# A second mixture-of-experts layer: from eight dense experts to routed slot tiles

### What does this kernel compute?

```python
def _L1_ffn_ref(x, router, experts_gate, experts_up, experts_down, shared_gate, shared_up, shared_down):
    TOP_K = 2
    NUM_EXPERTS = 8
    b, s, h = x.shape
    shared_act = jax.nn.silu(jnp.einsum('bsh,hd->bsd', x, shared_gate))
    shared_up_out = jnp.einsum('bsh,hd->bsd', x, shared_up)
    shared_out = jnp.einsum('bsd,dh->bsh', shared_act * shared_up_out, shared_down)
    router_probs = jax.nn.softmax(jnp.einsum('bsh,he->bse', x, router), axis=-1)
    topk_probs, topk_idx = jax.lax.top_k(router_probs, TOP_K)
    coef = jnp.sum(jax.nn.one_hot(topk_idx, E, dtype=x.dtype) * topk_probs[..., None], axis=2)
...
    gate = jnp.einsum('th,ehd->etd', x_flat, experts_gate)
    up = jnp.einsum('th,ehd->etd', x_flat, experts_up)
    expert_out = jnp.einsum('etd,edh->eth', jax.nn.silu(gate) * up, experts_down)
    routed = jnp.einsum('eth,te->th', expert_out, coef)
    return routed.reshape(b, s, h) + shared_out
...
    xn = _layernorm(x, axis=-1)
    x = x + _L1_attn_ref(xn, ...) + _L1_ffn_ref(xn, ...)
```

### Which lines change?

In layer 1 the routed experts no longer run on all tokens. Each token's row is scattered to the two slots of its experts (72 tiles of 128 slots, 18 units of four tiles), each tile is computed with the weights of its own expert, fetched tile by tile, and after the last unit both results of a token are gathered, weighted and added to the output of the shared expert, which stays dense (16 units). Gate and up products of a routed unit become eight float32 products of 128 columns where there were two of 512. The slots are filled with zeros first, at the start of layer 0, where all the weights of layer 1 were loaded; now only the shared ones are.

```diff
+        self.S1 = -(-(2 * self.TILES + self.E1 - 1) // GT) * GT
...
-LATEST = {0: 0.86, 1: 1.0}
+LATEST = {0: 0.86, 1: 0.9}
...
-def expert_lanes1(S, put):
-    NE, done = S.E1 + S.KC, lambda *name: [name] if name[1] >= 0 else []
-    for x in range(S.G * NE):
-        c, e = divmod(x, NE)
-        opens = e == 0 and c > 1
-        if opens:
-            put("sp", "group", ("group", (c,)), 0.6, done("stored_ff", c - 2), ("group", c), lands=2.5)
+def expert_lanes1(S, put, slots):
+    NS, done = S.G * S.KC, lambda *name: [name] if name[1] >= 0 else []
+    for x in range(NS + slots // GT):
+        shared, r, (c, e) = x < NS, x - NS, divmod(x, S.KC)
+        before = S.KC * (S.G - 2 + r) + S.KC - 1 if r < 2 else x - 2
+        if not shared:
+            for i in range(GT):
+                put("sp", "fetch", ("fetch", (x, i)), 3.0, [("routed",)] + (done("down", x - 2, 1) if r >= 2 else []),
+                    ("fetch", x, i), lands=4.0)
+            put("sp", "slot", ("slot", (x,)), 0.6, [("scattered", S.TILES - 1)] + (done("turn_x", x - 2, S.KC - 1) if r >= 2 else []),
+                ("slot", x), lands=3.0)
+            for k in range(S.KC):
+                put("pe", "turn_x", ("turn_x", (x, k)), 0.45, [("up", before), ("slot", x)] if k == 0 else [],
+                    ("turn_x", x, k), frees=("x taken", x, k))
+                put("act", "x", ("turn_x", (x, k)), 0.6, [("turn_x", x, k)], ("x taken", x, k))
+            ready = [("x taken", x, S.KC - 1), ("fetch", x, GT - 1)]
+        else:
+            ready = []
+            if e == 0 and c > 1:
+                put("sp", "group", ("group", (c,)), 0.6, done("stored_ff", c - 2), ("group", c), lands=2.5)
+                ready = [("group", c)]
         for lane, frees in (("gate", "gated"), ("up", "upped")):
             for k in range(S.KC):
-                after = done("gate", x) if lane == "up" else done("group", c) if opens else []
+                after = done("gate", x) if lane == "up" else ready
                 put("pe", lane, (lane, (x, k)), 0.86, after if k == 0 else [], (lane, x) if k == S.KC - 1 else None,
                     frees=(frees, x) if k == 0 else None)
         put("act", "gate", ("gate", (x,)), 0.6, [("gate", x)] + done("gated", x - 2), ("tanh", x))
@@ -688,9 +707,23 @@
             for n in range(2):
                 put("pe", "down", ("down", (x, h, n)), 0.44, [("upped", x)] if n == 0 else [],
                     ("down", x, h) if n == 1 else None, frees=("added", x, h) if n == 0 else None)
-            put("dve", "down", ("down", (x, h)), 0.97, [("down", x, h)] + (done("stored_ff", c - 1) if e == 0 else []), ("added", x, h))
-        if e == NE - 1:
+            if shared:
+                put("dve", "down", ("down", (x, h)), 0.97, [("down", x, h)] + (done("stored_ff", c - 1) if e == 0 else []), ("added", x, h))
+            else:
+                put("act", "down", ("down", (x, h)), 0.6, [("down", x, h)] + (done("slot stored", x - 1, h) if r else []), ("added", x, h))
+                put("sp", "store_slot", ("store_slot", (x, h)), 0.5, [("added", x, h)], ("slot stored", x, h), lands=2.5)
+        if shared and e == S.KC - 1:
             put("sp", "group", ("store_ff", (c,)), 0.5, [("added", x, 1)], ("stored_ff", c), lands=2.5)
+
+
+def combine_lanes1(S, put, slots):
+    done = lambda name, n: [(name, n)] if n >= 0 else []
+    for t in range(S.TILES):
+        put("sp", "ff", ("ff", (t,)), 0.6, [("stored_ff", S.G - 1)] + done("stored_mix", t - 2), ("ff", t), lands=2.5)
+        put("pool", "gather", ("gather", (t,)), 2.6, [("slot stored", S.G * S.KC + slots // GT - 1, 1)] + done("mixed", t - 2),
+            ("gathered", t), lands=2.5)
+        put("dve", "mix", ("mix", (t,)), 1.0, [("gathered", t), ("ff", t)], ("mixed", t))
+        put("sp", "store_mix", ("store_mix", (t,)), 0.5, [("mixed", t)], ("stored_mix", t), lands=2.5)
...
-            expert_lanes1(S, self.put)
+            route_lanes(S, self.put)
+            expert_lanes1(S, self.put, S.S1)
+            combine_lanes1(S, self.put, S.S1)
...
-def load_experts1(sp, a, keep):
-
-    wg, wu, wd, w_in = (keep[name] for name in ("wg", "wu", "wd", "w_in1"))
-    E = a["L1_ffn_experts_gate"].shape[0]
-    for w, name, shared in ((wg, "L1_ffn_experts_gate", "L1_ffn_shared_gate"),
-                            (wu, "L1_ffn_experts_up", "L1_ffn_shared_up")):
-        for e in range(E):
-            sp.dma_start(w[:, :, e * P:(e + 1) * P], a[name][e].rearrange("(k p) f -> p k f", p=P)).then_inc(w_in, 16)
-        sp.dma_start(w[:, :, E * P:], a[shared].rearrange("(k p) f -> p k f", p=P)).then_inc(w_in, 16)
-    sp.dma_start(wd[:, 0:E, :], a["L1_ffn_experts_down"].rearrange("e p c -> p e c")).then_inc(w_in, 16)
-    sp.dma_start(wd[:, E:, :], a["L1_ffn_shared_down"].rearrange("(e p) c -> p e c", p=P)).then_inc(w_in, 16)
+def load_shared1(sp, a, keep):
+
+    w_in = keep["w_in1"]
+    sp.dma_start(keep["wg"][:], a["L1_ffn_shared_gate"].rearrange("(k p) f -> p k f", p=P)).then_inc(w_in, 16)
+    sp.dma_start(keep["wu"][:], a["L1_ffn_shared_up"].rearrange("(k p) f -> p k f", p=P)).then_inc(w_in, 16)
+    sp.dma_start(keep["wd"][:], a["L1_ffn_shared_down"].rearrange("(e p) c -> p e c", p=P)).then_inc(w_in, 16)
...
-                load_experts1(sp, a, keep)
+                load_shared1(sp, a, keep)
+                fill_slots(sp, d["xs1"], keep["zeros"], filled)
...
+                elif kind == "fetch" and not stack:
+                    x, i = args
+                    r = x - NS
+                    ring = r % 2
+                    if r == i == 0:
+                        sp.wait_ge(routed, 1)
+                    else:
+                        apart(sp, tick)
+                    if r >= 2 and i == 0:
+                        wait_full(sp, ("added", x - 2, 1))
+                        apart(sp, tick)
+                    e = sp.value_load(route.expert[0:1, GT * r + i:GT * r + i + 1], min_val=0, max_val=S.E1 - 1)
+                    sp.dma_start(eg[ring][:, i], a["L1_ffn_experts_gate"][bass.ds(e, 1)].rearrange("o (k p) f -> p (o k) f", p=P))\
+                        .then_inc(weights_in[ring], 16)
+                    sp.dma_start(eu[ring][:, i], a["L1_ffn_experts_up"][bass.ds(e, 1)].rearrange("o (k p) f -> p (o k) f", p=P))\
+                        .then_inc(weights_in[ring], 16)
+                    sp.dma_start(ed[ring][:, i], a["L1_ffn_experts_down"][bass.ds(e, 1)].rearrange("o p c -> p (o c)"))\
+                        .then_inc(weights_in[ring], 16)
+                elif kind == "slot" and not stack:
+                    x, = args
+                    r = x - NS
+                    if r == 0:
+                        for n in range(ROWS_RING):
+                            sp.wait_ge(scattered[n], scattered_base + 32 * (S.TILES // ROWS_RING))
+                            apart(sp, tick)
+                    if r >= 2:
+                        wait_full(sp, ("x taken", x - 2, KC - 1))
+                        apart(sp, tick)
+                    sp.dma_start(slot_x[r % 2][:], d["xs1"][GT * r * P:GT * (r + 1) * P, :].rearrange("(n p) c -> p n c", p=P))\
+                        .then_inc(slot_in[r % 2], 16)
+                elif kind == "store_slot" and not stack:
+                    x, h = args
+                    wait_freed(sp, ("added", x, h))
+                    apart(sp, tick)
+                    at = (GT * (x - NS) + 2 * h) * P
+                    sp.dma_start(d["ys1"][at:at + 2 * P, :].rearrange("(n p) c -> p n c", p=P), slot_y[h][:])\
+                        .then_inc(slot_stored[h], 16)
+                elif kind == "ff":
+                    t, = args
+                    if t == 0:
+                        sp.wait_ge(ff_stored, 16 * S.G)
+                        apart(sp, tick)
+                    if t >= 2:
+                        sp.wait_ge(mix_stored[t % 2], 16 * (t // 2))
+                        apart(sp, tick)
+                    sp.dma_start(ff_x[t % 2][:], d["ff1"][:, t, :]).then_inc(ff_in[t % 2], 16)
+                elif kind == "store_mix":
+                    t, = args
+                    sp.wait_ge(mixed, t + 1)
+                    apart(sp, tick)
+                    sp.dma_start(d["ff1"][:, t, :], ff_x[t % 2][:]).then_inc(mix_stored[t % 2], 16)
...
+                elif kind == "turn_x" and not stack:
+                    x, k = args
+                    r = x - NS
+                    wait_full(act, ("x taken", x, k))
+                    if k == 0:
+                        wait_full(act, ("upped", KC * (S.G - 2 + r) + KC - 1 if r < 2 else x - 2))
+                    nc.scalar.copy(XT[r % 2][:, k], bank(("x taken", x, k))[:]).then_inc(work_act, 1)
+                elif kind == "down":
+                    x, h = args
+                    wait_full(act, ("added", x, h))
+                    if x > NS:
+                        act.wait_ge(slot_stored[h], 16 * (x - NS))
```

(104 more changed lines are left out.)

34 lines of the change are left out of this document (18 added, 16 removed).

### What does the profiler show before the change?

One profiled execution on the slowest core, in us unless ns is written; L12 is line 12 of the kernel. 1 busy time (PEld: TensorE's weight loads), 2 busy tenths in 40 slices (PEclk: granted clock), 3 DMA queues, 4 the chain that ended last, 5 costly groups with the idle time before them and its releaser, 6 DMA issues. The chain is left out here.

```text
span 3135.1 us, 49638 instructions
## 1 busy us (share of the span) xinstructions
PE 2766.0 (88%) x16814; PEld 1356.5 (43%) x16814; DVE 2433.3 (78%) x5943; ACT 1570.2 (50%) x3318; POOL 591.4 (19%) x786
## 2 busy tenths in 40 slices
PE   3629999999999999872874999999999999999899
PEld 2412455444444444212541444444444444444388
DVE  4858888988796878753877888888888888887266
ACT  1414666666666666650431455555555555555511
POOL 3237010101100110774102000000000000000254
PEclk8859999999999999985987999999999999999899
DMA  7574353334334241224869004040404040400264
GB/s 248 203 228 145 112 156 121 109 104 124 111 103 130 79 132 55 76 69 135 271 224 106 6 9 53 16 53 16 53 16 53 16 53 16 53 16 6 67 192 136
DMA packets 354868, 303.36 MB, mean 97 GB/s; under 512 B 147905, under 2 KB 312418, under 8 KB 353602
## 3 DMA queue, kind: packets, MB, share of 16 engines
q1 hardware_dynamic: 347602, 281.53, 34.2%
q0 software_dynamic: 7024, 18.76, 1.9%
HBM read 194.55 MB, written 105.66 MB: 96 GB/s over the span
## 5 line engine op out<-in xcount | busy, mean ns | idle before, releaser
L1215 ACT ACTIVATE layer_probs<-layer_score 128x512 f32<-128x512 f32 (+3 forms) x2560 | 1260.6, 533 | 1006.7 <-PE layer_score L1402 871.5
L1268 DVE TENSOR_REDUCE layer_peaks<-layer_max 128x1 f32<-128x512 f32 x1536 | 975.1, 683 | 81.1 <-PE layer_max L1436 76.1
L1436 PE MATMUL layer_max<-layer_KZ,layer_QT 128*128 128x512 bf16 (+3 forms) x2560 | 802.3, 352 | 103.6 <-DMA layer_KZ<-kp 48.7
L1402 PE MATMUL layer_score<-layer_QT,layer_KZ 128*128 128x512 bf16 (+3 forms) x2560 | 794.0, 350 | 44.6 <-ACT layer_probs L1215 34.4
L1417 PE MATMUL layer_sums<-layer_probs,layer_V 128*32 128x512 f32 (+3 forms) x5120 | 562.0, 542 | 29.0 <-POOL layer_probs L1171 28.8
L1271 DVE CUSTOM_DVE_ANT_0 layer_max<-layer_max,layer_reach 128x128 f32<-128x128 f32 (+3 forms) x1024 | 483.6, 511 | 110.9 <-PE layer_max L1436 106.9
L1436 PEld LDWEIGHTS layer_max<-layer_KZ,layer_QT 128*128 128x128 bf16 x2560 | 233.3, 98 | 576.3 <-issue 183.7
L1171 POOL TENSOR_SCALAR_AFFINE_SELECT layer_probs<-layer_probs 128x512 f32<-128x512 f32 x256 | 163.1, 638 | 1514.3 <-ACT layer_probs L1215 1514.1
L1402 PEld LDWEIGHTS layer_score<-layer_QT,layer_KZ 128*128 128x128 bf16 x2560 | 241.8, 97 | 438.0 <-ACT layer_probs L1215 256.0
L1417 PEld LDWEIGHTS layer_sums<-layer_probs,layer_V 128*32 128x32 f32 x5120 | 124.7, 109 | 284.0 <-issue 235.2
L1520 PE MATMUL layer_work<-wd,layer_hT 128*128 128x256 f32 x640 | 185.2, 381 | 0.5 <-DVE layer_gh L1356 0.5
(11 more groups left out here) (271 smaller groups left out, 2731.8 us busy)
## 6 DMA issues: line engine op xcount, KB each, us to landing
layer_w<-in_L_ffn_w SPq DMA_DIRECT2D x134, 512.0 KB, 4.2
layer_QT<-qp SPq DMA_DIRECT2D x48, 256.0 KB, 14.9
layer_KZ<-kp SPq DMA_DIRECT2D x48, 256.0 KB, 16.9
layer_slot_x<-xs SPq DMA_DIRECT2D x67, 128.0 KB, 2.5
ys<-layer_slot_y SPq DMA_DIRECT2D x67, 128.0 KB, 4.0
va<-prep_va SPq DMA_DIRECT2D x8, 1024.0 KB, 3.9
layer_V<-va SPq DMA_DIRECT2D x8, 1024.0 KB, 8.1
y<-layer_y SPq DMA_DIRECT2D x64, 128.0 KB, 2.0
```

Of the source, the lines that this page charges most:

```text
L1215: nc.scalar.activation(probs[:, m // 4 % QUADS, j, q0:TOK], score_b[m % SCORE_BANKS][:, q0:TOK], ACT.Exp)\
L1268: nc.vector.tensor_reduce(peaks[:, 4 * t + j, ch:ch + 1], max_b[k % MAX_BANKS][:], AX_X, ALU.max)\
L1402: nc.tensor.matmul(dst[:, q0:TOK], keys, queries, start=True, stop=True).then_inc(score_full, 1)
L1436: nc.tensor.matmul(dst[:, 0:w], queries, keys, start=True, stop=True).then_inc(peak_full, 1)
```

### How fast was the old version?

| | |
|---|---|
| time, median of 3 | 3138.83 us (3135.39 to 3139.83) |
| profiled execution | 3136.84 us, its span 3135.1 us |
| TensorE busy | 2766.0 us (88%) |
| VectorE busy | 2433.3 us (78%) |
| ScalarE busy | 1570.2 us (50%) |
| GpSimd busy | 591.4 us (19%) |
| mean granted TensorE clock | 0.95 |

### Did it help?

Run time went down by 0.68%.

The changed kernel took 3114.55 us (median of 5, 3112.74 to 3123.24), against 3137.39 us for the kernel before in the same comparison: ratio 0.9932, 95% interval 0.9921 to 0.9943. That is 23 us faster where 171 us had been forecast, and far outside the range. The profiled execution has a span of 3112.8 us.

A forecast was written before the change was run, and what follows sets the result against it. TensorE was taken to bound layer 1 before and after the change. The terms, -235 + 10 + 20 + 25 + 10 = -170 us, gave a forecast of 2966 us, with a range of 2920 to 3015 us.

The forecast's parts named there:

- the same three places: Estimated losses: 20 us of TensorE stalls, about 10 us routing at layer 1's start, about 10 us zero fill in layer 0.
- VectorE's own forecast: Layer 1: VectorE gives up 150 us, gets 64 mixing steps and routing, ends at some 960 us against TensorE's 1010.
- TensorE loses 517 - 282 = 235 us: Layer 1: 80 dense units, 517 us, become 16 dense (103 us) and 18 routed (179 us), so TensorE loses 235 us.
- 20 us of TensorE stalls: Layer 1: TensorE stands still where fixed orders wait for gathers or VectorE, estimated at 20 us.
- the way in which it could fail: Assumed durations put gathers or mixes too early; queues, combine and fill cost over 235 us: about 3160 us; slower 0.04.
- 10 us of routing at the start of layer 1: Start of layer 1: the routing gives back about 10 us of the gain.
- 10 us for the zero fill: Layer 0: 9.4 MB of fill replaces 3.1 MB of expert weights ahead of the row loads, about 10 us more.
- 20 to 25 us of tail: End of layer 1: gather, mix and store of 32 tiles start after the last unit, some 3.5 us a tile.

### Why was the prediction right in its direction and wrong in its size?

**The main cause.** The change does take off TensorE what layer 1 was bound by, but 104 us of that are lost again, where the prediction had allowed 40 us for the same three places. Most of it, 84 us in layer 1, are waits that arise because the fixed orders of the engines assume loads that come much sooner than they do; about 20 us are a zero fill queued ahead of layer 0's rows. Three edits that change no arithmetic (31 us instead of 8 assumed for a head pair's loads, 38 us more for the first row of the scatter, and the zero fill spread over layer 0) bring the changed kernel from 3114.55 to 3010.28 us.

**What bounds the kernel: right in the main.** The prediction had TensorE as the bound of layer 1, before the change and after it. With 288 float32 products of 128 columns more in the kernel with the three edits the time grew by 53.9 us, which it wouldn't have if VectorE, about 90% busy in undisturbed slices, had set the pace. VectorE's own forecast, some 960 us in the stage, met 952.

**TensorE loses 517 - 282 = 235 us: 80 us more than its busy time lost, and not because of the prices.** Layer 1's busy time fell from 1247.0 to 1092.5 us, by 154.5, and by 166.6 with the three edits. The term was built from busy times of groups, 1.04 us for a product of 512 columns. But a group's busy time also counts the time in which neighbours from other groups are in the pipeline: the groups of matmuls of layer 1 before the change (1640 to 2962 us of the span) add up to 1648 us where the engine was busy 1247 us, 1.32 times as much, and after the change to 1424 us. So each price was too high. The 128 column product was put at 0.38 us, where doubling all of them measured 0.187 us. For the others the starts in the trace say it (TensorE before the change; start, us):

```profile
2869.13 1.02 PE L1507 MATMUL layer_work<-layer_XT,wg 128*128 128x512 f32 x2
2869.99 0.38 PE L1402 MATMUL layer_score<-layer_QT,layer_KZ 128*128 128x512 bf16 x1
2870.21 0.38 PE L1436 MATMUL layer_max<-layer_KZ,layer_QT 128*128 128x512 bf16 x1
2870.42 0.38 PE L1402 MATMUL layer_score<-layer_QT,layer_KZ 128*128 128x512 bf16 x1
2870.64 0.59 PE L1520 MATMUL layer_work<-wd,layer_hT 128*128 128x256 f32 x2
2871.07 0.38 PE L1436 MATMUL layer_max<-layer_KZ,layer_QT 128*128 128x512 bf16 x1
```

and after it, four products of 128 columns:

```profile
2514.13 1.05 PE L1646 MATMUL layer_work<-layer_XT,layer_eu 128*128 128x128 f32 x8
2515.02 0.59 PE L1521 MATMUL layer_score<-layer_QT,layer_KZ 128*128 128x512 bf16 x2
```

From start to next start a float32 product of 512 columns takes 0.86 us, one of 256 takes 0.43, one of 128 takes 0.22, and by the same reading a transpose takes 0.11. A dense unit is then 5.16 us and not 6.5, a routed one 6.18 and not 9.9, and the change takes 64 x 5.16 - 18 x 6.18 = 219 us of products off TensorE. The errors on the two sides of the subtraction nearly cancel, which was luck, and explain 16 of the 80 us. The other 64 us are short gaps: a product of 512 columns in bfloat16 is recorded with 0.38 us, but the next can start after 0.22, so TensorE counts as busy in a short wait between two. As an estimate, with every product at the distance that its kind has in undisturbed stretches (the lower quartile of the starts there), layer 1 holds 1164 us of products in 1308 us before the change, 945 in 1272 after it, and 948 in 1188 with the three edits. What TensorE waited for in the short gaps was not isolated. The Trainium skill says in Perfetto Trace Analysis, Identifying the Most-Contended Engine, that matmul busy time is not a good measure of how close TensorE is to its roofline. By that statement this case's trace agrees, with 154.5 us of busy time where the starts say 219.

**20 us of TensorE stalls: the step that failed.** The prediction named the way in which it could fail (a fixed order, laid out with assumed durations) and then gave it 20 us without laying the assumptions beside the trace. The program assumed 8 us of issuing and 3 us of transfer for the loads of a head pair. The profile of the kernel before already gave a median of 16.9 us to landing for one key load, and a pair has six of them and as many query loads; in the changed kernel it was 30 us from the first issue to the last key (2509.6 to 2539.5 us). Before the change the trace shows no such pause behind the first pair; that the dense experts filled the time until the keys were needed is argued. In the changed kernel the maxima of the next pair come right behind their load in the order, and TensorE stood still for 6, 17 and 19 us, and 13.5 us for tokens that were queued likewise. With 31 us assumed, the waits for keys fell from 90.9 to 48.8 us, the kernel took 41 us less, and layer 1 by itself 51 us.

**10 us of routing at the start of layer 1: too small.** The routing itself was not the cost. GpSimd waited 51.4 us for the first row of the scatter, which was queued behind the loads of two head pairs, and the causal masks waited behind it, and TensorE 19.3 us for a mask. With masks ahead of the scatter the kernel took 25 us less, and layer 1 by itself 32 us. The prediction had quoted the same pattern in layer 0, where GpSimd waited 33.9 us, and hadn't carried it over to layer 1.

**10 us for the zero fill: right in kind, half in size.** The fill held back the rows of layer 0, whose wait grew from 33.9 to 46.4 us, and layer 0 ended 20.5 us later. With the fill spread over later head pairs the kernel took 20 us less.

**20 to 25 us of tail because of the gather and mix: mostly another cause.** The tail did grow, from 89 to 132 us between the last maxima product and the end of layer 1. About 8 of the 43 us are the combine's: without gather and mix layer 1 was 8 us shorter, though the kernel's time fell by 3 us only, within the spread of the runs. The rest of the combine (2822 to 2934 us) is hidden behind scores that are left: 173 exponentials come after the last maxima product, where there were 104. That the maxima run further ahead because TensorE has less else to do is argued. A rival is untested: the change also tells the plan to be done with the experts at 0.9 of attention instead of 1.0, so the last dense units, which stood among the scores up to 2935 us before, are gone from the tail.

**The sum.** Freed of the three losses, the change is worth 3137 - 3010 = 127 us. The prediction's own figures give 171 + 40 = 211 us for such a kernel, so 84 us are still missing. In its layer 1 TensorE's busy time is 68 us more than the 235 us term leaves, and its idle time has grown by 47 us (from 61 to 108) where 20 to 25 us of tail had been allowed; the layer begins 10 us earlier than before the change. Told by the starts, 219 us of products went from layer 1 and 36 us of time did. Of the 183 us between them two edits gave back 84, and 99 us, the longer tail and the short gaps among them, stay without an experiment that isolates them.

### What carries over to other kernels?

Where the engines' orders are laid out from assumed durations, compare each assumed duration of a load with the trace before taking work away: a load that was hidden by work is exposed when the work goes, and the order then has to be laid out anew with the real durations. Price TensorE work by the distance from one start to the next in a dense stretch, or by doubling some of it and timing the kernel, and not by the busy time of a group, which overlaps with that of its neighbours. Busy time can stay behind the work that was taken away: an engine that counts as busy can still stand in short gaps. Before an engine is given a wait for a transfer, look at what is ahead of that transfer in its queue and what is behind the wait in the engine's order.

### What was not expected of the hardware?

A load can hold the issuing queue for as long as the loads before it take to move. The four value loads of a head pair (128 KB each) kept SyncE's queue for 25.5 us, while the twelve query and key loads before them were issued in 6 us. By the single records 22.5 of the 25.5 us are the second value load, and its issue ends at 2538.7 us, 0.9 us before the last key lands (2539.5). For each of the eight head pairs of layer 1 this issue ends within 1.1 us of that landing; behind the first pair it held the queue 22.5 to 24.0 us. So what held it is likely the loads ahead; no run changed that. The DMA share in the slice from 2520 to 2540 us was 1.04 at only 113 GB/s. Everything that SyncE had to do next waited as long; at the start of layer 1 this was the first row of the scatter, behind 27.1 us of value loads.

A single pause also takes the clock down. In the slice with the 17 us wait the mean granted clock was 0.63, and 0.86 in the next, in a stretch where it is otherwise 1.00 (2.4 GHz), so part of both slices was at the lower level of 1.2 GHz. The Trainium skill says in TensorE: Matmul & The Clock Gate, Part 1, that an idle TensorE drops to 1.2 GHz; the trace agrees, with that 0.63. How much of the 104 us is due to the clock was not measured apart.
